# A recurrent layer, a local attention and experts on one core: the first attention in another order, query-key halves through one bank

## The chip, the cores and the metric

The kernel runs as one program on one core of a Trainium2 chip. The metric is device microseconds of one execution, lower is better; a kernel's time is the median of several executions. The profile is one further execution.

## The reference

Four blocks follow one another. Only the first and the second matter here.

```python
# block 1, "L0_attn": a selective state-space recurrence over 4 x 2048 rows of 256
xz = einsum('bld,ed->ble', hidden_states, in_proj_w); x, z = split(xz)
u = silu(conv(x) + conv_b); x_dbl = einsum('bld,ed->ble', u, x_proj_w)
delta = softplus(einsum('blr,dr->bld', dt_lo, dt_proj_w) + dt_proj_b)
h = exp(d_t * A) * h + (d_t * u_t) * b_t; y_t = einsum('bdn,bn->bd', h, c_t)
y = (y + u * D_param) * silu(z); out = einsum('bld,ed->ble', y, out_proj_w)
...
# block 2, "L0_ffn": two layers of attention in windows of 128, then a gated MLP
h = shift_token(x); q, k, v = split(h @ wqkv, 3)          # 8 heads of 64
q = l2norm(q) * qs; k = l2norm(k) * ksc; q, k = rotary_xpos(q, k)
o = local_attention(q, k, v); x = x + o @ wo               # own window and the one before
```

Block 2 reads the normalised input of block 1, not its result, so queries and keys of its first layer are computed while the recurrence runs.

## The kernel before

The program is a row of blocks with a barrier between them: the recurrence (`mamba`), then for two layers `attention` and `gated`, then routing, experts and a last stage. Inside a block each of the five engines has its own list of instructions, written out by hand as calls of small helpers; an engine runs its list in order, and semaphores (`s_...`) hold an instruction back until another engine has counted up to a value. Nothing is scheduled by a tool: the order in the code is the order on the chip.

**Recurrence.** 8192 rows are cut into 16 chunks of 512 (`c`), and a chunk into 16 steps (`n`, four groups of 128 channels by four groups of states). A step has four tiles of 128x512: ScalarE makes the decay (`decay`, L544), VectorE scans (`scan`, L592) and weighs (`weigh`, L603), GpSimd makes the drive (`drive`, L685) and weighs one of the four, TensorE folds the states into `p_acc` (`add_states`, L370). The decays go to four banks `p_h`, so ScalarE is at most one step ahead of VectorE. Beside this, `front(c, n)` on TensorE and ScalarE does the projections of the next chunk `f = c + 1` and the output projection of the chunk before, a portion in each step, through three banks `p_f[0..2]`. Part of it are eight query-key halves per chunk (`queries_keys(f, i)`: TensorE L281 and L283, ScalarE's eviction L417 to one of two buffers `qs`, SP's store `store_qk`), at TensorE's steps 5 to 14 and ScalarE's 6 to 15; the halves 3 and 5 use bank 0 and the others bank 1. Half 3 waits on TensorE until ScalarE has evicted the last delta projection (`s_rl`, L461); `add_states` of the step is queued behind it. The output projection (L308) is evicted in three parts (L477, L479).

**First attention.** 64 tiles of 128 rows (`t`), eight heads in two halves A and B of four. In the round of tile `t` the engines also prepare tile `t + 2` (`f`). ScalarE copies its ready queries and keys to the bank `p_qk` (`bring`, L1069) and squares them (L1075). VectorE multiplies them by the rotation tables (`rotate`, L1178 to L1183) and sums the squares per head (L1187, L1189). GpSimd takes the power -1/2 of the sums (L1237), adds the rotated halves (L1239), scales keys (L1245) and makes the next table (L1227). TensorE turns queries and keys (`turn_qk`, L930), computes scores of a half (`scores`, L948), turns probabilities (`turn_prob`, L965), weighs values (L978) and projects (`project`, L987; it comes in two parts); `values` (L918) are made for tile `t + 2`. VectorE takes the row minima of negated scores (`maxima`, L1148), scales the exponentials of ScalarE (L1045) by the inverse sums (`normalise`, L1131 and L1135), copies half of the turned probabilities (L1166) and adds the residual (L1158). Both halves of scores share the bank pair `p_s`, both halves of turned probabilities `p_t`. The second attention (`made` false) runs the same helpers in another branch.

Of the kernel before, what the change touches and what calls it, by code (L numbers as in the profile page):

```python
# [14 lines left out]
P = 128  # L15
# [129 lines left out]
def mamba(nc, ctx, A, rows, x_in, ssm_out, qk_d, ident, mhalf, zrow):  # L145
# [67 lines left out]
    with nc.Block() as block:  # L213
        @block.tensor
        def _(pe):
# [23 lines left out]
            def convolve(f, q):  # L239
                if q < 3:  # L240
                    pe.wait_ge(s_xr, 4 * f + q + 2)
                else:
                    pe.wait_ge(s_u, 4 * f + 1)
                for i in range(WC):
# [20 lines left out]
            def queries_keys(f, i):  # L265
# [4 lines left out]
                elif i == 3:  # L270
                    pe.wait_ge(s_rl, 4 * f + 4)
                elif i == 4:
                    pe.wait_ge(s_qe, 8 * f + 3)
                elif i == 6 and f > 1:
                    pe.wait_ge(s_so, 3 * (f - 2) + 3)
                elif i == 6:
                    pe.wait_ge(s_qe, 8 * f + 5)
                elif i > 0:
                    pe.wait_ge(s_qe, 8 * f + (i if i != 5 else 4))
                k = 0 if i in (3, 5) else 1  # L280
                pe.matmul(p_f[k][:], xT[:, 0, 1 + j * P:1 + (j + 1) * P], w_qk[:, 0, n * INNER:(n + 1) * INNER], start=True,  # L281
                          stop=False)
                pe.matmul(p_f[k][:], xT[:, 1, j * P:(j + 1) * P], w_qk[:, 1, n * INNER:(n + 1) * INNER], start=False,  # L283
                          stop=True).then_inc(s_qk, 1)

            def out_proj(e, j):

                part = max(j - 1, 0)
                if j == 0:
                    pe.wait_ge(s_yz, 4 * e + 4)  # L290
                    if e + 2 < NC:
                        pe.wait_ge(s_rl, 4 * (e + 2) + 3)
                    elif e + 2 == NC:
                        pe.wait_ge(s_zr, 4 * (NC - 1) + 3)
                    else:
                        pe.wait_ge(s_so, 3 * (e - 1) + 2)
                elif j == 2:
                    pe.wait_ge(s_so, 3 * e + 1)
                elif j == 3:
                    if e + 2 < NC:  # L300
                        pe.wait_ge(s_qe, 8 * (e + 2) + 5)
                    elif e + 2 == NC:
                        pe.wait_ge(s_qe, 8 * NC)
                    else:
                        pe.wait_ge(s_so, 3 * e)
                o = D if j == 1 else 0
                for q in range(Q):
                    ins = pe.matmul(p_f[(2, 2, 1)[part]][:, o:o + D], sz[e % 2][:, q, j * P:(j + 1) * P], w_out[:, q, :],  # L308
                                    start=(q == 0), stop=(q == Q - 1))
                if j > 0:  # L310
                    ins.then_inc(s_op, 1)

            def in_z(f, q):
                if q == 0 and f > 1:
                    pe.wait_ge(s_so, 3 * (f - 2) + 2)
                elif q == 0:
                    pe.wait_ge(s_rl, 4 * f + 3)
                elif q == 1:
                    pe.wait_ge(s_qe, 8 * f + 6)
                else:  # L320
                    pe.wait_ge(s_zr, 4 * f + q - 1)
                project(2 - 2 * (q % 2), DI + q * P, s_inz)

            def front(c, n):
# [5 lines left out]
                elif n in (1, 2, 3, 4) and here:  # L330
                    convolve(f, n - 1)
                elif n == 5 and here:
                    x_proj(f)
                    queries_keys(f, 0)
# [4 lines left out]
                elif n in (8, 9, 10, 11):  # L339
                    if c > 0:  # L340
                        out_proj(c - 1, n - 8)
                    if here and n < 11:
                        queries_keys(f, n - 5)
                    elif here:
                        in_z(f, 0)
                elif n == 12 and here:
                    in_z(f, 1)
                    queries_keys(f, 6)
                elif n == 13 and here:
                    in_z(f, 2)  # L350
                    in_z(f, 3)
                elif n == 14:
                    if 0 < f <= NC:
                        queries_keys(f - 1, 7)
                    if here:
                        turn(f)
# [33 lines left out]
        def _(act):  # L390
# [22 lines left out]
            def queries_keys(f, i):  # L413
# [3 lines left out]
                act.activation(qs[i % 2][:], p_f[0 if i in (3, 5) else 1][:], ACT.Copy).then_inc(s_qe, 1)  # L417
# [7 lines left out]
            def in_z(f, q):  # L425
                if q == 0 and f > 1:
                    act.wait_ge(s_op, 3 * (f - 1))
# [42 lines left out]
            def out_proj(e, part):  # L470
                if part == 0 and e > 0:
                    act.wait_ge(s_st, 32 * e)
                elif part == 1:
                    act.wait_ge(s_st, 32 * e + 16)
                act.wait_ge(s_op, 3 * e + part + 1)
                if part == 0:
                    act.activation(so[:].rearrange("p j d -> p (j d)"), p_f[2][:], ACT.Copy).then_inc(s_so, 1)  # L477
                else:
                    act.activation(so[:, part - 1], p_f[3 - part][:, 0:D], ACT.Copy).then_inc(s_so, 1)  # L479

            def front(c, n):
                if n in (3, 5) and c >= -1:
                    silus(c, (n - 3) // 2)
                if n in (10, 11, 12) and c > 0:
                    out_proj(c - 1, n - 10)
                if n == 13 and c + 2 < NC:
                    norm(c + 2)
                f = c + 2 if n > 14 else c + 1
                if n == 15 and 0 < f <= NC:
                    queries_keys(f - 1, 7)  # L490
                if f < 0 or f >= NC:
                    return
                if n in (0, 1):
                    in_x(f, 2 * n)
                    in_x(f, 2 * n + 1)
# [2048 lines left out]
```

## Time and profile before

| | us |
|---|---|
| median of 3 runs | 6289.21 (6281.97 to 6293.22) |
| the profiled execution, its own time | 6288.68 |
| its span, first to last instruction | 6287.0 |
| TensorE busy (matmuls) | 5223.2 (83%) |
| VectorE busy | 4310.6 (69%) |
| GpSimd busy | 3317.9 (53%) |
| ScalarE busy | 2927.4 (47%) |

The shares are averages over stages with different limits. The recurrence ends near 1947 us and the first attention near 2990; the rest of the span is the first gated stage, the second attention and gated stage, and the experts. What a change in a stage is worth is read from that stage: from its busy times, from what ends an engine's idle time, and from the timeline of one of its periods.

### The profile page before, as it was taken

The page shows a single profiled execution, that of the slowest core. Times are in us where ns is not written, and L with a number is a line of the kernel's source. Part 1 is how long each engine was busy: PE and PEld are TensorE (multiplying, and loading weights), DVE is VectorE, ACT ScalarE, POOL GpSimd, SP SyncE. Part 2 cuts the span into 40 slices and gives each one's busy share as a digit, 9 for nine tenths or more (in the row PEclk, how much of TensorE's full clock was granted, in tenths as well). Part 3 has the DMA queues.
Part 4 walks back from the last instruction along what each step waited for, and adds up shares of the span by engine and source line. Part 5 has one row for each costly group of instructions (what it writes and reads, how often), then busy time and mean ns, then how long its engine had stood idle before and what let it go on. Part 6 is the DMA issues. An engine that isn't in the chain of part 4 may idle for free. (4 is left out here: it accounts for less than half of the span.)

```text
span 6287.0 us, 79736 instructions
## 1 busy us (share of the span) xinstructions
PE 5223.2 (83%) x25900; PEld 3063.5 (49%) x25900; DVE 4310.6 (69%) x8814; ACT 2927.4 (47%) x6218; POOL 3317.9 (53%) x1922
## 2 busy tenths in 40 slices
PE   7777777777765888887999899999899967786878
PEld 2222222223213666665555566666555544444755
DVE  4999999999996788787333678777633354552349
ACT  5766767767764666665111355555411122221233
POOL 5988888988885444443111344444311145654424
PEclk9889889889877999999999999999999988988988
DMA  6555555555542222221221111111111152333856
GB/s 149 138 140 138 143 136 143 144 130 145 148 116 72 80 78 86 81 76 61 65 58 46 46 35 35 35 33 33 53 51 51 44 177 87 108 96 87 221 174 191
DMA packets 530737, 617.26 MB, mean 98 GB/s; under 512 B 76465, under 2 KB 406149, under 8 KB 526228
## 3 DMA queue, kind: packets, MB, share of 16 engines
q1 hardware_dynamic: 493524, 590.78, 34.3%
q10 hardware_dynamic: 9152, 19.19, 0.9%
q0 software_dynamic: 27648, 2.19, 0.4%
q8 instruction: 210, 3.44, 0.2%
q14 instruction: 203, 1.66, 0.1%
HBM read 429.41 MB, written 251.91 MB: 108 GB/s over the span
## 5 line engine op out<-in xcount | busy, mean ns | idle before, releaser
L685 POOL TENSOR_TENSOR db<-durep,brep 128x2048 f32<-128x2048 f32 x256 | 1160.1, 4532 | 227.2 <-DVE p_h L592 215.4
L1237 POOL TENSOR_TENSOR rn<-n,mhalf 128x16 f32<-128x16 f32 x128 | 375.1, 2931 | 1033.0 <-DVE n L1189 1033.0
L544 ACT ACTIVATE p_h<-dlrep,am 128x512 f32<-128x512 f32 x1024 | 703.0, 691 | 184.5 <-DVE hh L603 159.5
L592 DVE TENSOR_TENSOR_SCAN p_h<-p_h,hlast,db 128x512 f32<-128x512 f32 x576 | 717.7, 1277 | 0.0
L370 PE MATMUL p_acc<-hh,fold 128*32 128x512 f32 x2048 | 296.6, 653 | 297.5 <-DVE hh L603 296.5
L603 DVE TENSOR_TENSOR hh<-p_h,crep 128x512 f32<-128x512 f32 x768 | 515.5, 671 | 0.0
L2000 POOL DMA_INDIRECT dispatched<-xe,idx x384 | 378.4, 986 | 257.5 <-DVE idx L1950 146.9
L1056 ACT ACTIVATE probT<-p_t 128x512 f32<-128x512 f32 x256 | 153.0, 598 | 657.0 <-PE p_t L965 657.0
L978 PE MATMUL p_o<-probT,v 128*64 128x128 f32 x4096 | 404.8, 279 | 63.5 <-DVE probT L1166 60.2
L1535 POOL TENSOR_TENSOR grstd<-grstd,mhalf 128x4 f32<-128x4 f32 x32 | 32.6, 1019 | 791.1 <-DVE grstd L1462 791.1
L978 PEld LDWEIGHTS p_o<-probT,v 128*64 128x64 f32 x4096 | 343.0, 136 | 151.6 <-DVE probT L1166 90.6
L1715 PE MATMUL rp_h<-rxT,ws 128*128 128x512 f32 (+1 forms) x384 | 234.7, 767 | 128.9 <-DVE sh L1960 69.4
L1499 DVE SCALAR_TENSOR_TENSOR ghid<-p_a,b,gg 128x512 f32<-128x512 f32 x160 | 120.1, 751 | 321.1 <-ACT gg L1446 321.1
L1135 DVE TENSOR_SCALAR probA<-probA,rden 128x256 f32<-128x256 f32 x512 | 330.2, 705 | 4.7 <-DVE rden L1131 0.2
L673 POOL TENSOR_TENSOR hh<-hs,crep 128x512 f32<-128x512 f32 x256 | 327.2, 1278 | 2.6 <-DVE hs L592 2.6
L227 PE MATMUL p_f<-mxT,w_in 128*128 128x512 f32 x512 | 287.8, 704 | 31.6 <-ACT mxT L411 26.6
L1446 ACT ACTIVATE gg<-p_g,b 128x512 f32<-128x512 f32 x160 | 110.0, 687 | 437.6 <-PE p_a L1389 437.6
L948 PE MATMUL p_s<-qkT 64*128 64x128 f32 x4096 | 300.0, 286 | 10.1 <-DVE nb L1148 4.5
L1239 POOL TENSOR_TENSOR rot_cos<-rot_cos,rot_sin 128x1024 f32<-128x1024 f32 x128 | 302.2, 2361 | 0.0
L1389 PE MATMUL p_g<-ghT,w 128*128 128x512 f32 x640 | 301.8, 594 | 0.0
L1389 PE MATMUL p_a<-ghT,w 128*128 128x512 f32 x640 | 300.7, 592 | 0.0
L592 DVE TENSOR_TENSOR_SCAN hs<-p_h,hlast,db 128x512 f32<-128x512 f32 x192 | 244.8, 1275 | 75.0 <-ACT p_h L544 74.2
(266 smaller groups left out, 11915.9 us busy)
## 6 DMA issues: line engine op xcount, KB each, us to landing
dlrep<-delta_rows SPq DMA_DIRECT2D x256, 256.0 KB
durep<-drive_rows SPq DMA_DIRECT2D x256, 256.0 KB
ew<-in_L_ffn_w SPq DMA_DIRECT2D x192, 176.0 KB
first_queries_keys<-qs SPq DMA_DIRECT2D x128, 256.0 KB, 3.1
qk<-first_queries_keys SPq DMA_DIRECT2D x64, 512.0 KB, 3.8
brep<-bc_rows SPq DMA_DIRECT2D x64, 256.0 KB
crep<-bc_rows SPq DMA_DIRECT2D x64, 256.0 KB
delta_rows<-dl SPq DMA_DIRECT2D x64, 256.0 KB
```

The lines of the kernel that those rows point to most:

```text
L544: act.activation(p_h[:, (i % BANKS) * CH:(i % BANKS + 1) * CH], dlrep[use % 2][:, j], ACT.Exp, scale=am[:, q, j, g:g + 1]).then_inc(s_ex, 1)
L592: dve.tensor_tensor_scan(out=state, data0=bank, data1=db[s % 2][:, j], initial=0.0 if first else hlast[:, i % TILES:i % TILES + 1], op0=AL ...
L603: dve.tensor_tensor(out=hh[s % 2][:, j], in0=p_h[:, (i % BANKS) * CH:(i % BANKS + 1) * CH], in1=crep[c % 2][:, s % NG], op=ALU.mult).then_ ...
L673: pool.tensor_tensor(out=hh[s % 2][:, 0], in0=hs[s % 2][:], in1=crep[c % 2][:, s % NG], op=ALU.mult).then_inc(s_hp, 1)
L685: pool.tensor_tensor(out=db[s % 2][:], in0=durep[use % 2][:], in1=brep[c % 2][:, g:g + 1, :].to_broadcast([P, 4, CH]), op=ALU.mult).then_i ...
L948: ins = pe.matmul(p_s[:, at:at + P], here[g * DK:(g + 1) * DK, c:c + P], there[g * DK:(g + 1) * DK, INNER + c:INNER + c + P], start=True, ...
L978: ins = pe.matmul(p_o[(h % 2) * DK:(h % 2 + 1) * DK, (h // 2) * P:(h // 2 + 1) * P], vv[u][:, h * DK:(h + 1) * DK], probT[:, j, w, :], sta ...
L1135: ins = dve.tensor_scalar(prob[half][:, j], prob[half][:, j], rden[:, h:h + 1], None, ALU.mult)
L1237: pool.tensor_tensor(out=rn[k][:], in0=n2[k][:], in1=mhalf[:], op=ALU.pow).then_inc(s_rn, 1)
L1239: pool.tensor_tensor(out=rc[:], in0=rc[:], in1=rsn[:], op=ALU.add).then_inc(s_rot, 1)
L1389: ins = pe.matmul(dst[:], w1[:, f, o + j * P:o + (j + 1) * P], hT[:, f, :], start=(f == 0), stop=(f == DH - 1))
L2000: pool.indirect_dma_start(out=xb_d, out_offset=bass.IndirectOffsetOnAxis(ap=idx[c % 2][:, j, m:m + 1], axis=0), in_=xe[c % NX3][:, j], in_ ...
```

## The change

In the recurrence all query-key halves go through bank 1. Half 0 is made in step 1 and evicted in step 2; half 1 in 6 and 7, half 2 in 7 and 9, halves 3 to 7 in steps 9 to 13 with their evictions one step later. A convolution that uses bank 1 gets a wait for the eviction of half 0. The output projection is evicted as two tiles of 128x512. The norm of chunk `c + 2` moves on ScalarE from step 13 to step 11, and the stores on SP are put in the order of the new evictions. In the attention the branch `made` (the first layer) gets an order of its own on TensorE, ScalarE, VectorE and GpSimd, and the sums of squares (`square_sums`) move from the end of `rotate` to the next round. The helpers' work is the same.

```diff
             def queries_keys(f, i):
...
-                elif i == 3:
-                    pe.wait_ge(s_rl, 4 * f + 4)
...
+                if i == 0:
+                    pe.wait_ge(s_xr, 4 * f + 4)
+                elif i == 1:
+                    pe.wait_ge(s_u, 4 * f + 3)
+                else:
+                    pe.wait_ge(s_qe, 8 * f + i)
...
             def out_proj(e, half):
+                if e > 0 or half > 0:
+                    act.wait_ge(s_st, 32 * e + 16 * half)
+                act.wait_ge(s_op, 2 * e + half + 1)
+                act.activation(so[:].rearrange("p j d -> p (j d)"), p_f[2 - 2 * half][:], ACT.Copy).then_inc(s_so, 1)
...
+            store_qk(0, 0)
             spread_bc(0)
-            for i in range(5):
-                store_qk(0, i)
+            store_qk(0, 1)
             store_delta(0, 0)
             spread_delta(0, 0)
-            store_qk(0, 5)
-            store_qk(0, 6)
+            store_qk(0, 2)
+            store_qk(0, 3)
             store_xn(1)
...
+            for f in range(NT):
+                if made:
+                    add_halves(f)
+                    inverse_norm(f)
+                    scale_keys(f)
+                    if f + 2 < NT:
+                        scale_table(f + 2)
+                    query_scale(f)
```

ScalarE's order in the first attention: all four exponentials of A now stand ahead of the copy of the output (`turn_out`), and the copy of turned A stands between the second and the third exponential of B.

VectorE in the first attention, one round, before, from the last maximum of half B on (`nb` is the maximum, `xo` the result of the tile before):

```order
L1148 ISA nb 128x1
L1131 RECIPROCAL rden<-den_0 128x4
L1135 TENSOR_SCALAR probA<-probA,rden 128x256 x4
L1166 COPY probT<-p_t 128x512
L1158 TENSOR_TENSOR xo_0<-p_o,res_0 128x256
L1131 RECIPROCAL rden<-den_0 128x4
L1135 TENSOR_SCALAR probB<-probB,rden 128x256 x4
L1178 TENSOR_TENSOR rot_cos<-p_qk,tab_0 128x1024
L1181 TENSOR_TENSOR rot_sin<-p_qk,tab_0 128x16x32
L1183 TENSOR_TENSOR rot_sin<-p_qk,tab_0 128x16x32
L1187 TENSOR_REDUCE n_0<-sq 128x16
L1189 TENSOR_SCALAR n_0<-n_0 128x16
```

After, from the last maximum of half A to the first of half B:

```order
L1128 ISA nb 128x1
L1171 TENSOR_REDUCE n_0<-sq 128x16
L1173 TENSOR_SCALAR n_0<-n_0 128x16
L1111 RECIPROCAL rden<-den_0 128x4
L1115 TENSOR_SCALAR probA<-probA,rden 128x256 x4
L1128 ISA probB,nb<-p_s,msk,qsc_0 128x256
```

The sums of squares and the scaling of half A now stand between the two sets of maxima; before, the sums stood behind the rotation and the scaling behind both sets. After, from the last maximum of half B on:

```order
L1128 ISA nb 128x1
L1146 COPY probT<-p_t 128x512
L1138 TENSOR_TENSOR xo_0<-p_o,res_0 128x256
L1111 RECIPROCAL rden<-den_0 128x4
L1115 TENSOR_SCALAR probB<-probB,rden 128x256 x4
L1158 TENSOR_TENSOR rot_cos<-p_qk,tab_0 128x1024
L1161 TENSOR_TENSOR rot_sin<-p_qk,tab_0 128x16x32
L1163 TENSOR_TENSOR rot_sin<-p_qk,tab_0 128x16x32
L1146 COPY probT<-p_t 128x512
```

The copy of half A follows the maxima of B directly, and the copy of half B ends the round.

TensorE in the first attention, one round, before (`p_s` scores, `p_o` weighted values or projection, `p_v` turned input or values):

```order
L948 MATMUL p_s<-qkT_0 128x128 x8
L900 MATMUL p_v<-ident,hx_0 128x128 x2
L978 MATMUL p_o<-probT,v_0 64x128 x8
L948 MATMUL p_s<-qkT_0 128x128 x8
L987 MATMUL p_o<-wo,oT 128x256 x2
L918 MATMUL p_v<-wqkv,hT 128x512 x2
L965 MATMUL p_t<-ident,probA 128x128 x8
L987 MATMUL p_o<-wo,oT 128x256 x2
L930 MATMUL p_t<-ident,rot_cos 128x128 x8
```

After:

```order
L919 MATMUL p_s<-qkT_0 128x128 x8
L871 MATMUL p_v<-ident,hx_0 128x128 x2
L949 MATMUL p_o<-probT,v_0 64x128 x8
L919 MATMUL p_s<-qkT_0 128x128 x8
L889 MATMUL p_v<-wqkv,hT 128x512 x2
L936 MATMUL p_t<-ident,probA 128x128 x8
L958 MATMUL p_o<-wo,oT 128x256 x4
L901 MATMUL p_t<-ident,rot_cos 128x128 x8
```

The first two matmuls of the projection moved behind the turning of half A, to the other two.

TensorE in the recurrence, steps 7 to 9 of a chunk, before (`xd` delta projection, `w_qk` query-key half, `fold` the states):

```order
L262 MATMUL p_f<-xd,w_dt 128x512 x2
L281 MATMUL p_f<-w_qk,mxT 128x512
L283 MATMUL p_f<-w_qk,mxT 128x512
L370 MATMUL p_acc<-hh,fold 32x512 x4
L308 MATMUL p_f<-w_out,sz 128x256 x4
L281 MATMUL p_f<-w_qk,mxT 128x512
L283 MATMUL p_f<-w_qk,mxT 128x512
L366 MATMUL p_acc<-uu,skipw 128x512
L370 MATMUL p_acc<-hh,fold 32x512 x4
```

After:

```order
L264 MATMUL p_f<-xd,w_dt 128x512 x2
L278 MATMUL p_f<-w_qk,mxT 128x512
L280 MATMUL p_f<-w_qk,mxT 128x512
L349 MATMUL p_acc<-hh,fold 32x512 x4
L295 MATMUL p_f<-w_out,sz 128x256 x4
L345 MATMUL p_acc<-uu,skipw 128x512
L349 MATMUL p_acc<-hh,fold 32x512 x4
```

The query-key half between the first output projection and the fold of step 8 is gone from there; it is made in step 9.

## Rows read from the trace of the kernel before

**Rows 1.** Windows by stage: start:end length, busy us (instructions) per engine, clock, DMA.
```profile
86.00:1947.00 1861.00, 1410.90 (x4452) 517.97 (x4451) 1724.89 (x1996) 1278.42 (x2524) 1631.04 (x674) 0.87 0.56 136
1947.00:2990.00 1043.00, 820.22 (x6557) 618.91 (x6555) 795.00 (x2190) 610.24 (x1539) 476.52 (x322) 0.98 0.26 79
```

**Rows 2.** Timeline of DVE, first attention, one tile: start, us, instruction [idle before <-releaser].
```profile
2314.55 0.47 DVE L1148 CUSTOM_DVE_ANT_0 probA<-p_s,msk,qsc 128x256 f32<-128x256 f32 x1
...
2317.62 0.48 DVE L1148 CUSTOM_DVE_ANT_0 probB<-p_s,msk,qsc 128x256 f32<-128x256 f32 x1 [1.38 <-PE p_s L948]
...
2319.45 2.40 DVE L1135 TENSOR_SCALAR probA<-probA,rden 128x256 f32<-128x256 f32 x4
2323.17 0.69 DVE L1166 COPY probT<-p_t 128x512 f32<-128x512 f32 x1 [1.32 <-PE p_t L965]
2324.06 0.42 DVE L1158 TENSOR_TENSOR xo<-p_o,res 128x256 f32<-128x256 f32 x1 [0.20 <-PE p_o L987]
...
2324.61 1.14 DVE L1135 TENSOR_SCALAR probB<-probB,rden 128x256 f32<-128x256 f32 x4
...
2328.00 1.21 DVE L1187 TENSOR_REDUCE n<-sq 128x16 f32<-128x1024 f32 x1
...
2329.32 0.69 DVE L1166 COPY probT<-p_t 128x512 f32<-128x512 f32 x1
2329.93 0.48 DVE L1148 CUSTOM_DVE_ANT_0 probA<-p_s,msk,qsc 128x256 f32<-128x256 f32 x1
```

**Rows 3.** Timeline of PE, the same tile.
```profile
2314.68 1.58 PE L978 MATMUL p_o<-probT,v 128*64 128x128 f32 x16 [0.89 <-DVE probT L1166]
2316.30 1.16 PE L948 MATMUL p_s<-qkT 64*128 64x128 f32 x16
2317.39 1.13 PE L987 MATMUL p_o<-wo,oT 128*128 128x256 f32 x4
2318.36 1.88 PE L918 MATMUL p_v<-wqkv,hT 128*128 128x512 f32 x4
2322.00 1.06 PE L965 MATMUL p_t<-ident,probA 128*128 128x128 f32 x8 [1.76 <-DVE probA L1135]
2322.90 1.03 PE L987 MATMUL p_o<-wo,oT 128*128 128x256 f32 x4
2324.12 1.06 PE L930 MATMUL p_t<-ident,rot_cos 128*128 128x128 f32 x8 [0.19 <-DVE probT L1166]
...
2328.74 0.44 PE L900 MATMUL p_v<-ident,hx 128*128 128x128 f32 x2
```

**Rows 4.** Timeline of POOL, the same tile.
```profile
2314.11 2.93 POOL L1237 TENSOR_TENSOR rn<-n,mhalf 128x16 f32<-128x16 f32 x1 [7.79 <-DVE n L1189]
...
2319.93 1.04 POOL L1245 TENSOR_TENSOR rot_cos<-rot_cos,rn 128x512 f32<-128x512 f32 x1
2320.93 0.77 POOL L1227 TENSOR_TENSOR tab<-base,fac 128x256 f32<-128x256 f32 x1
```

**Rows 5.** Timelines of POOL and DVE in the prologue of the recurrence.
```profile
25.73 1.02 POOL L646 TENSOR_TENSOR nrs<-nrs,mhalf 128x4 f32<-128x4 f32 x1 [15.25 <-DVE nrs L576]
...
25.84 0.86 DVE L622 TENSOR_SCALAR skipw<-ident,dpar 128x128 f32<-128x128 f32 x4
```

**Rows 6.** Waits from 200 to 1900 us: total us, times, longest.
```profile
DVE hs L592 <- ACT p_h L544: 100.8, 62, 3.0
```

**Rows 7.** Timelines of DVE, PE, ACT and DVE in one chunk of the recurrence.
```profile
695.17 1.28 DVE L592 TENSOR_TENSOR_SCAN hs<-p_h,hlast,db 128x512 f32<-128x512 f32 x1 [2.09 <-ACT p_h L544]
...
738.22 2.07 PE L281 MATMUL p_f<-w_qk,mxT 128*128 128x512 f32 x2 [3.98 <-ACT dl L461]
...
742.09 0.60 ACT L417 ACTIVATE qs<-p_f 128x512 f32<-128x512 f32 x1 [3.93 <-PE p_f L283]
...
743.63 1.28 DVE L592 TENSOR_TENSOR_SCAN hs<-p_h,hlast,db 128x512 f32<-128x512 f32 x1 [2.85 <-ACT p_h L544]
```

**Rows 8.** Line 417 (ACT's eviction of query-key halves): idle before it, us, times.
```profile
  DMA first_queries_keys<-qs: 10.7, 2
```

More of the change, by code:

```diff
@@ L307, in out_proj @@
                 for q in range(Q):
-                    ins = pe.matmul(p_f[(2, 2, 1)[part]][:, o:o + D], sz[e % 2][:, q, j * P:(j + 1) * P], w_out[:, q, :],
-                                    start=(q == 0), stop=(q == Q - 1))
-                if j > 0:
+                    ins = pe.matmul(p_f[2 - 2 * half][:, (j % 2) * D:(j % 2 + 1) * D],
+                                    sz[e % 2][:, q, j * P:(j + 1) * P], w_out[:, q, :], start=(q == 0), stop=(q == Q - 1))
+                if j % 2 == 1:
@@ L341, in front @@
                         out_proj(c - 1, n - 8)
[L342 to L356, printed above, removed]
+                    if here and n > 8:
+                        queries_keys(f, n - 6)
+                elif n in (12, 13) and here:
+                    in_z(f, 2 * n - 24)
+                    in_z(f, 2 * n - 23)
+                    queries_keys(f, n - 6)
+                elif n == 14 and here:
+                    turn(f)
                 elif n == 15 and here:
@@ L468, in softplus, with out_proj @@
                 act.activation(e, e, ACT.Ln, bias=one[:]).then_inc(s_ln, 1)
[L470 to L479, printed above, removed]
+            def out_proj(e, half):
+                if e > 0 or half > 0:
+                    act.wait_ge(s_st, 32 * e + 16 * half)
+                act.wait_ge(s_op, 2 * e + half + 1)
+                act.activation(so[:].rearrange("p j d -> p (j d)"), p_f[2 - 2 * half][:], ACT.Copy).then_inc(s_so, 1)
             def front(c, n):
@@ L559, in _ @@
                     front(c, n)
-            for part in range(3):
-                out_proj(NC - 1, part)
+            for half in range(2):
+                out_proj(NC - 1, half)
         @block.vector
@@ L1196, in _ @@
                 now, f = 0 <= t < NT, t + 2
-                if t >= 1:
-                    turn_prob(t - 1, 1)
-                if now:
-                    maxima(t, 0)
-                if now and made:
-                    maxima(t, 1)
-                    normalise(t, 0)
-                    turn_prob(t, 0)
-                elif now:
-                    normalise(t, 0)
-                    maxima(t, 1)
-                if t >= 1:
-                    residual(t - 1)
-                if now and not made:
-                    turn_prob(t, 0)
-                if now:
-                    normalise(t, 1)
-                if f < NT:
-                    rotate(f)
+                if made:
+                    if now:
+                        maxima(t, 0)
+                    if 0 <= t + 1 < NT:
+                        square_sums(t + 1)
+                    if now:
+                        normalise(t, 0)
+                        maxima(t, 1)
+                        turn_prob(t, 0)
+                    if t >= 1:
+                        residual(t - 1)
+                    if now:
+                        normalise(t, 1)
+                    if f < NT:
+                        rotate(f)
+                    if now:
+                        turn_prob(t, 1)
+                else:
+                    if t >= 1:
+                        turn_prob(t - 1, 1)
+                    if now:
+                        maxima(t, 0)
+                        normalise(t, 0)
+                        maxima(t, 1)
+                    if t >= 1:
+                        residual(t - 1)
+                    if now:
+                        turn_prob(t, 0)
+                        normalise(t, 1)
+                    if f < NT:
+                        rotate(f)
+                        square_sums(f)
         @block.gpsimd
```

204 lines of the change are left out of this document (103 added, 101 removed).

## The prediction

> **What bounds the kernel now.** I began with the page's shares and found none near 100%, so I cut the span by stage. The first view is the table of windows: the recurrence takes 86 to 1947 us, the first attention 1947 to 2990 [rows 1]. The diff changes these two stages alone; the second attention runs the same helpers by the branch that keeps the old order. The later stages are taken as unchanged.
>
> In the **first attention** VectorE works 795 of 1043 us and TensorE 820, ScalarE 610 and GpSimd 477 [rows 1]: no engine is full, so engines wait for each other in turn. The second view is therefore the timeline of one tile. It repeats exactly: maxima of half A start at 2314.55 and again at 2329.93, **15.38 us a tile** [rows 2], 64 tiles in the stage. VectorE stands still three times in it: 1.38 us for the scores of half B (TensorE may write them only when the maxima of A have read the bank), 1.32 us for the turned probabilities of half A, and 0.20 us for the output projection [rows 2]. A fourth loss hides in a busy row: the four scalings of half A took 2.40 us, those of half B, same shape, 1.14 [rows 2]. During the slow ones GpSimd ran the key scaling (2319.93, 1.04 us) and the next table (2320.93, 0.77 us) [rows 4]; during the fast ones it ran nothing. The reader is to see that VectorE's tile is 15.38 - 1.38 - 1.32 - 0.20 - 1.26 = 11.22 us of work and 4.16 of waiting.
>
> TensorE's row of the same tile [rows 3]: from turning the queries and keys (2324.12) to the end of turning the input (2329.18) it runs 5.06 us without a pause; then, taking each start to the next start, weighted values B 1.62, scores B 1.09, project 0.97 + 1.03, values 1.88, turned A 0.90. Together 12.55 us. It runs at the high clock level (0.98 granted [rows 1]).
>
> In the **recurrence** VectorE works 1725 of 1861 us, GpSimd 1631 [rows 1]: VectorE's scans bound it, and only its idle time can be won. That was 100.8 us in the 1700 us between 200 and 1900, waiting for ScalarE's decays [rows 6]. One chunk shows where: 2.09 us at 695.17, behind a pair of SiLUs and their table loads (there are two such pairs a chunk), and 2.85 us at 743.63 [rows 7]. The last is a ring of waits: ScalarE stands 3.93 us at the eviction of a query-key half (742.09) for TensorE, and TensorE had stood 3.98 us (738.22) for ScalarE's last delta eviction, after which its matmul ran at the low clock level, 2.07 us [rows 7].
>
> **The change, part by part.**
>
> *Attention, VectorE order.* The sums of squares of the next tile and the scaling of half A now stand between the two sets of maxima. The sums (1.32 us from 2328.00 to 2329.32 [rows 2]) and the scaling cover the 1.38 us for scores B, since scores take 1.09 to 1.16 [rows 3] and start as soon as maxima A are done. Maxima B (about 1.6 us: 1.83 from 2317.62 to 2319.45 less the reciprocal [rows 2]) stand between scaling A and its copy, where 1.32 us were idle: TensorE's turning takes 1.06 [rows 3], so that wait is covered too. Nothing is added or removed on VectorE: the same instructions move. If the cover failed, 1.38 and 1.32 us a tile would come back.
>
> *Attention, GpSimd order.* The adding of halves now runs right after the rotation, under copies, maxima and sums; the power starts only after the sums, that is about 1.6 + 1.3 = 2.9 us into the tile, just as scaling A begins. Power 2.93 and key scaling 1.04 [rows 4] end near 7.0 us; the table follows, then the small query scale. The slow scaling of A is back to 1.14 us if the power does not hinder VectorE. The trace shows no scaling under this power. The nearest row is in the prologue: a power of 128x4 ran from 25.73 for 1.02 us, and four scalings of 128x128 ran inside it, 0.86 us together, 277 to 280 ns each [rows 5]. So the extra cost is bounded by 0 and by the whole power and what follows it (rival 1); I take 0, the row of the same operation.
>
> The Trainium skill, page "SBUF — State Buffer", section "Who interferes with whom", says that VectorE in its two-port mode and GpSimd exclude each other, the first to issue keeping the shared pair for its whole instruction. By that rule the 2.93 us power would block scaling A, and the tile would be that of rival 1. The trace agrees for the key scaling and the table, and disagrees for the power of rows 5.
>
> *Attention, TensorE order.* Both halves of the projection stand together behind the turning of A, and values ahead of it. What is late next? The residual on VectorE now waits for: weighted values B 1.62, scores B 1.09, values 1.88, turning A 0.90, projection 0.97 + 1.03 [rows 3], a hand-over of 0.13 (2323.93 to 2324.06 [rows 2, 3]). From there VectorE runs residual, scaling B and rotation, 3.94 us (2324.06 to 2328.00), and the copy of B, 0.69 [rows 2], with a second hand-over of the same 0.13 to weighted values B of the next tile. This closes a loop: 7.49 + 0.13 + 3.94 + 0.69 + 0.13 = **12.38 us**. TensorE alone needs 12.55 by its rows, a little less when its groups follow one another, since ends overlap then (scores B is 1.16 long, and the next group starts after 1.09 [rows 3]). VectorE alone needs 11.22. The keys on GpSimd are ready near 7.0, TensorE asks for them near 7.6: hidden, with 0.5 us to spare. ScalarE's queue gets the same instructions; turning A's copy stands between its exponentials, and it is 610 of 1043 us busy now [rows 1], about 9.5 of 12.4 then. SP issues the same loads, each two tiles ahead; a load queued behind the store of a tile still has over one tile of time. I take 12.40: (15.38 - 12.40) x 63 periods = **188 us saved**. Bounds: 12.0 (all hand-overs and tails overlap) gives 213, 13.6 (each of six exchanges between engines 0.2 us later) gives 112.
>
> *Recurrence.* Query-key halves move to one bank and are evicted a step behind their making; the output projection goes in two evictions of 512 columns instead of three; the norm moves two steps ahead. TensorE no longer waits in step 8 for the last delta eviction with the states' fold queued behind it, so the ring of rows 7 opens. Per chunk the idle time for decays is 100.8 / 14.6 = 6.9 us (a chunk is 1861/16 = 116 us), of which 2 x 2.09 stay with the SiLUs; 2.7 can go. Fifteen chunks carry such work: 41 us. Upper bound 3.93 a chunk, the eviction's whole stand [rows 7], 59 us; lower bound 0. ScalarE loses one short eviction a chunk, hidden.
> The prologue pays: the store of the third half is now queued on SP behind the eight spreads of the first delta, and with two buffers ScalarE's fifth eviction waits for it, ahead of the first decay. Such waits cost 10.7 us in two places before [rows 8]; both shrink, a longer one comes. Bounds -10 and +10; I take +4. Recurrence: **-37 us**.
>
> *Sum.* The profiled execution took 6288.7 us (span 6287.0), the median of the runs 6289.2; they are the same to 0.01%. 6288.7 - 188 - 37 = **6064 us**.
>
> **The rivals.**
> 1. *The power blocks scaling A (slower).* If the power holds VectorE off as key scaling and table do, the first scaling ends after the power (near 6.1 instead of 3.5), the next waits for the keys, the next for the table, as the 1.04 and 0.77 us rows did [rows 4]; scaling A ends near 8.3 instead of 4.2, and the loop through TensorE grows by about 3.9 to 16.3 us: 63 x 0.92 = 58 us more, less 37: 6310. It decides for slower once the block costs over 2.98 + 37/63 = 3.6 us a tile. For it: 2.40 against 1.14. Against it: rows 5. If only the first scaling waits, the tile is near 15.1 and the time 6234.
> 2. *A later link.* The exponentials, fed by the copy of queries and keys that waits for the rotation, or scaling B meeting the table, hold the loop a further 1.0 us: tile 13.4, 63 x 1.98 = 125, time 6127.
> 3. *The recurrence does not gain*: the stall moves to another eviction; 6288.7 - 188 + 4 = 6105. For it: ScalarE still makes the same evictions in the same steps.
>
> **How the numbers follow.** Forecast (12.0 to 13.0 us a tile, 20 to 55 us in the recurrence): 0.74, about 6020 to 6120. Rival 2: 0.12. Rival 3: 0.04. Rival 1: 0.06 in full, 0.04 in part. Range 6020 to 6160: it holds the forecast, rivals 2 and 3 and the bound of 13.6 us, and leaves out rival 1 and what is beyond. About 0.2% is what a measurement of this kernel can tell from no change. Faster: 0.74 + 0.12 + 0.04 + part of rival 1 = 0.92; slower 0.06; within 0.2%: 0.02.
>
> **What would show it.** Right: maxima A repeat every 12.0 to 13.0 us; VectorE's wait for scores B and for turned A gone from the waits, a new one of about 1 us at the residual for the projection; all eight scalings near 350 ns; TensorE near full in the stage. In the recurrence the wait of the query-key eviction for TensorE nearly gone, the 2.09 us behind the SiLUs still there. Wrong: scalings of over 1 us under the power, or a tile over 13.6 us.

## The result and the profile after

The changed kernel took **6061.09 us** (median of 8 runs, 6039.26 to 6077.24), the kernel before 6290.3 beside it (8 runs): a ratio of 0.9639, interval 0.9622 to 0.9656. The profiled execution took 6046.02 us (span 6044.3), 15 below that median, so the stages add up to more than the medians do:

| stage | before, us | after, us | difference |
|---|---|---|---|
| start to the first scan | 86.7 | 94.4 | +7.7 |
| first scan to last scan | 1853.0 | 1806.8 | -46.2 |
| 64 tiles of the first attention, first to last start | 969.8 | 778.9 | -190.9 |
| all else | 3377.5 | 3364.2 | -13.3 |

Of the last row, 4.2 us lie at the two ends of the attention, which the diff also reorders (last scan to first tile 50.9 to 48.9 us, last tile to the first matmul of the gated stage 38.2 to 36.1). The other 9 lie in stages that the diff leaves alone.

The windows of the two stages, columns as in [rows 1]:

```profile
94.00:1908.00 1814.00, 1386.86 (x4451) 504.15 (x4451) 1721.92 (x1996) 1275.89 (x2511) 1623.81 (x672) 0.88 0.57 139
1908.00:2757.00 849.00, 801.22 (x6558) 621.86 (x6556) 712.77 (x2191) 599.14 (x1538) 466.83 (x322) 0.97 0.31 97
```

TensorE now works 801 of 849 us in the attention (820 of 1043 before), VectorE 713 instead of 795: the difference is scalings that no longer stand still. VectorE's timeline of one tile, beside [rows 2]:

```profile
2321.36 0.48 DVE L1128 CUSTOM_DVE_ANT_0 probA<-p_s,msk,qsc 128x256 f32<-128x256 f32 x1
...
2322.99 1.21 DVE L1171 TENSOR_REDUCE n<-sq 128x16 f32<-128x1024 f32 x1
...
2324.52 1.14 DVE L1115 TENSOR_SCALAR probA<-probA,rden 128x256 f32<-128x256 f32 x4
2325.58 0.48 DVE L1128 CUSTOM_DVE_ANT_0 probB<-p_s,msk,qsc 128x256 f32<-128x256 f32 x1
...
2327.20 0.68 DVE L1146 COPY probT<-p_t 128x512 f32<-128x512 f32 x1
2328.93 0.42 DVE L1138 TENSOR_TENSOR xo<-p_o,res 128x256 f32<-128x256 f32 x1 [1.05 <-PE p_o L958]
...
2332.86 0.68 DVE L1146 COPY probT<-p_t 128x512 f32<-128x512 f32 x1
2333.69 0.48 DVE L1128 CUSTOM_DVE_ANT_0 probA<-p_s,msk,qsc 128x256 f32<-128x256 f32 x1
```

The tile takes 2333.69 - 2321.36 = **12.33 us** instead of 15.38. Both waits of [rows 2] are gone, the scaling of A takes 1.14 instead of 2.40, and one wait of note is left, 1.05 us for the projection. GpSimd and TensorE in the same tile, beside [rows 4] and [rows 3]:

```profile
2324.48 2.93 POOL L1229 TENSOR_TENSOR rn<-n,mhalf 128x16 f32<-128x16 f32 x1 [1.41 <-DVE n L1173]
2327.56 1.04 POOL L1244 TENSOR_TENSOR rot_cos<-rot_cos,rn 128x512 f32<-128x512 f32 x1
2328.56 0.73 POOL L1224 TENSOR_TENSOR tab<-base,fac 128x256 f32<-128x256 f32 x1
```

```profile
2321.47 1.58 PE L949 MATMUL p_o<-probT,v 128*64 128x128 f32 x16
2323.12 1.16 PE L919 MATMUL p_s<-qkT 64*128 64x128 f32 x16
2324.21 1.98 PE L889 MATMUL p_v<-wqkv,hT 128*128 128x512 f32 x4
2326.03 1.04 PE L936 MATMUL p_t<-ident,probA 128*128 128x128 f32 x8
2326.91 1.89 PE L958 MATMUL p_o<-wo,oT 128*128 128x256 f32 x8
2328.81 1.06 PE L901 MATMUL p_t<-ident,rot_cos 128*128 128x128 f32 x8
2329.80 1.58 PE L949 MATMUL p_o<-probT,v 128*64 128x128 f32 x16
```

The power starts within 0.1 us of the scaling of A and does not slow it. TensorE's groups follow each other without an idle time, so its row looks like the bound now; the experiments on what bounds the tile try this.

VectorE's waits in the recurrence from 200 to 1900 us (total, times, longest), beside [rows 6], and the idle time before ScalarE's eviction of query-key halves:

```profile
DVE hs L561 <- ACT p_h L513: 61.7, 41, 2.4
DVE sz L578 <- PE p_acc L349: 15.2, 13, 2.1
```

```profile
  DMA first_queries_keys<-qs: 14.5, 2
  PE p_f L280: 12.9, 5
```

The wait for decays fell from 100.8 to 61.7 us. The evictions' waits for TensorE were 67.8 us in 31 places before and are 12.9 in 5; their wait for a store's DMA grew from 10.7 [rows 8] to 14.5. Summed by step from VectorE's timeline (idle time before each instruction, mean of chunks 1 to 14), the idle time of a chunk is:

| step | 0 | 4 | 6 | 8 | 10 | 11 | others | sum |
|---|---|---|---|---|---|---|---|---|
| before | 0.92 | 2.03 | 2.06 | 0.52 | 2.28 | 0.55 | 0.25 | 8.62 |
| after | 0.16 | 2.03 | 2.06 | 1.12 | 0 | 0.25 | 0.02 | 5.64 |

### The profile page after: what moved, and what is told of

Read it like the earlier page. It is cut to its first block and busy times, and to the rows that moved or that the text cites. A ratio compares the mean times of both kernels' runs of the same rounds, so it can differ in the third digit from the quotient of the medians.

```text
span 6044.3 us, 79989 instructions
## 1 busy us (share of the span) xinstructions
PE 5176.2 (86%) x25900; PEld 3051.5 (50%) x25900; DVE 4225.1 (70%) x8814; ACT 2911.9 (48%) x6202; POOL 3305.3 (55%) x1922
## 5 line engine op out<-in xcount | busy, mean ns | idle before, releaser
L349 PE MATMUL p_acc<-hh,fold 128*32 128x512 f32 x2048 | 315.6, 692 | 343.1 <-DVE hh L572 341.6
L349 PEld LDWEIGHTS p_acc<-hh,fold 128*32 128x32 f32 x2048 | 42.4, 114 | 560.7 <-DVE hh L572 537.3
L919 PE MATMUL p_s<-qkT 64*128 64x128 f32 x4096 | 299.3, 286 | 12.6 <-DVE nb L1128 4.8
L1429 PE MATMUL p_y<-w,ghid 128*128 128x256 f32 x1280 | 284.8, 382 | 0.0
L919 PEld LDWEIGHTS p_s<-qkT 64*128 64x128 f32 x4096 | 250.1, 188 | 65.9 <-DVE nb L1128 42.5
```

Of the source, the lines that this page charges most:

```text
L349: ins = pe.matmul(p_acc[32 * j:32 * j + 32, :], fold[:], hh[s % 2][:, j], start=False, stop=(g == NG - 1), skip_group_check=True)
L919: ins = pe.matmul(p_s[:, at:at + P], here[g * DK:(g + 1) * DK, c:c + P], there[g * DK:(g + 1) * DK, INNER + c:INNER + c + P], start=True, ...
```

## The experiments

Tiles below are medians over the 63 periods of the first attention. Most runs are single executions, while the changed kernel's own executions spread over 38 us, so they are read from the tile and the scans and not from the whole time. Where a run carries two edits, they lie in the two stages and each is read from its stage.

**Each part alone.** `rec_only` is the changed kernel with the old attention, `att_only` the old kernel with the new attention.

```diff
 # rec_only, in attention()
-                        square_sums(t + 1)
...
+                    maxima(t, 1)
+                    normalise(t, 0)
+                    turn_prob(t, 0)
 # att_only, in mamba()
-                pe.wait_ge(s_qe, 8 * f + i)
+                elif i == 3:
+                    pe.wait_ge(s_rl, 4 * f + 4)
```

> The recurrence's part alone; the attention as before. If the two parts add up as the stages of the two traces say (first scan 86.7 to 94.4, scans 1853.0 to 1806.8 us), the time falls by 38 us to about 6252, and the first attention keeps 15.38 us a tile. Rival: part of the 38 us came from the attention (the next block's loads and code); then less than 30 us.

> The attention's part alone; the recurrence as before. The 64 tiles at 12.33 instead of 15.38 us give 63 x 3.05 = 192 us, so about 6098, with scans as before. Rival: the tile needs the recurrence's new last steps; then the tile differs from 12.33.

Beside 6279.03 us of the kernel before, `rec_only` took 6238.96 (ratio 0.9945, 0.9928 to 0.9962) and `att_only` 6084.92 (0.9693, 0.9676 to 0.9709): -40 and -194 us. Tiles were 15.38 and 12.33, scans 1805.9 and 1855.5 us. The parts do not touch each other: the product of the two ratios is 0.9640, and both together gave 0.9639.

**One engine's old order put back, the rest of the change kept** (in these diffs the calls of a branch stand in one line, without their conditions).

```diff
 # pool_old
-                    add_halves(f); inverse_norm(f); scale_keys(f); scale_table(f + 2); query_scale(f)
+                    scale_table(f + 1); inverse_norm(f); add_halves(f); query_scale(f); scale_keys(f)
 # pe_old
-                        values(f); turn_prob(t, 0); project(t - 1, 0); project(t - 1, 1)
+                        project(t - 1, 0); values(f); turn_prob(t, 0); project(t - 1, 1)
 # dve_old
-                    maxima(t, 0); square_sums(t + 1); normalise(t, 0); maxima(t, 1); turn_prob(t, 0); ...; rotate(f); turn_prob(t, 1)
+                    turn_prob(t - 1, 1); maxima(t, 0); maxima(t, 1); normalise(t, 0); turn_prob(t, 0); ...; rotate(f); square_sums(f)
 # act_old
-                    exps(t, 0, (2, 3)); turn_out(t - 1); ...; exps(t, 1, (0, 1)); turn_prob(t, 0); exps(t, 1, (2, 3)); turn_qk(t + 1); values(f)
+                    turn_out(t - 1); exps(t, 0, (2, 3)); ...; exps(t, 1, (0, 1, 2, 3)); turn_prob(t, 0); values(f); turn_qk(t + 1)
```

> The changed kernel with GpSimd's old order in the first attention (table, power, add, query scale, keys). If GpSimd's order carries the gain through the keys: turning 1.0, weighted values A 1.5, turning B 1.0, scores A 1.1, maxima A 1.63, sums 1.33, power 2.93, add 2.36, query scale 0.25, keys 1.04, hand-overs 0.3 close a loop of about 14.5 us a tile, +137 us. The keys' scaling then runs beside the scaling of half B and slows it to about 2 us. If GpSimd's order is only a convenience, the tile stays at 12.3 to 12.5.

> The changed kernel with TensorE's old order in the first attention (first half of the projection ahead of the values). ScalarE's copy of the output ends at 2324.5, TensorE would ask for it at 2324.2: 0.3 us a tile, 12.3 to 12.7 us, at most +20 us. If instead the order of TensorE carries the gain, the tile goes back to over 14 us.

> The changed kernel with VectorE's old order in the first attention (maxima A, maxima B, scaling A, copy A, ... sums after the rotation). VectorE's own work is 11.22 us; the waits for scores B (1.38) and for turned A (1.32) come back: 13.9 us a tile, +99 us, and the scaling of half A stays fast (1.14), since GpSimd keeps its new order. If the gain lay in GpSimd's order alone, the tile stays under 13.

> The changed kernel with ScalarE's old order in the first attention (the copy of the output between the exponentials of A, the copy of turned A behind all of B). ScalarE waits at the output's copy until weighted values B are done, the last two exponentials of A are about 0.45 us later and the scaling of A with them; VectorE has 1.05 us to spare at the residual. 12.3 to 12.6 us a tile, at most +17 us. If ScalarE's order carries the gain: over 13.

| put back | tile, us | expected | time of the run |
|---|---|---|---|
| nothing | 12.33 | | 6046.02 |
| GpSimd's order | 16.64 | 14.5 | 6297.75 |
| TensorE's order | 13.08 | 12.3 to 12.7 | 6088.93 |
| VectorE's order | 17.34 | 13.9 | 6344.09 |
| ScalarE's order | 12.89 | 12.3 to 12.6 | 6079.47 |

The first row is the profiled execution of the changed kernel; beside the others the kernel before took 6279.03 us (GpSimd's and TensorE's) and 6281.63 (VectorE's and ScalarE's). All four came out dearer than expected: each order is needed, and the new orders of the other three with VectorE's or GpSimd's old one are worse than the kernel before (15.38). `pool_old` shows why the sum of 14.5 fell short. GpSimd, VectorE and TensorE of one tile:

```profile
2347.05 2.93 POOL L1229 TENSOR_TENSOR rn<-n,mhalf 128x16 f32<-128x16 f32 x1 [9.07 <-DVE n L1173]
2349.95 2.35 POOL L1233 TENSOR_TENSOR rot_cos<-rot_cos,rot_sin 128x1024 f32<-128x1024 f32 x1
...
2352.84 1.04 POOL L1244 TENSOR_TENSOR rot_cos<-rot_cos,rn 128x512 f32<-128x512 f32 x1
```

```profile
2352.04 2.00 DVE L1115 TENSOR_SCALAR probB<-probB,rden 128x256 f32<-128x256 f32 x4
```

```profile
2354.10 1.07 PE L901 MATMUL p_t<-ident,rot_cos 128*128 128x128 f32 x8 [2.74 <-issue]
2355.09 2.86 PE L949 MATMUL p_o<-probT,v 128*64 128x128 f32 x16
2357.89 1.40 PE L936 MATMUL p_t<-ident,probB 128*128 128x128 f32 x8
```

The keys come late by the chain foreseen and slow the scaling of B to 2.00 us. TensorE stands 2.74 us for them. The turning that follows takes its usual 1.07 us, but then the weighted values take 2.86 instead of 1.58 and the turning of B 1.40 instead of 1.09, 1.6 us that the sum did not hold. The window around them has a granted clock of 0.65 (third number from the end), where the stage of the changed kernel has 0.97:

```profile
2354.00:2357.80 3.80, 3.70 (x24) 3.32 (x24) 2.46 (x4) 1.51 (x2) 0.62 (x1) 0.65 0.65 211
```

Two neighbouring tiles of the same run show that the clock is the cause. TensorE stands 2.73 us in both and the other engines work equally long, but one tile keeps the full clock (1.00) and the other does not (0.90):

```profile
2442.08:2457.13 15.05, 12.25 (x104) 9.55 (x102) 12.06 (x34) 9.32 (x25) 7.40 (x5) 1.00 0.25 71
2457.13:2473.77 16.64, 13.84 (x104) 10.96 (x102) 12.06 (x34) 9.32 (x25) 7.40 (x5) 0.90 0.31 104
```

In 14 of the 63 tiles the clock stays full; their median is 15.05 us. So 1.6 of the 2.1 us over the sum of 14.5 are the clock, and 0.55 stay open.

In `dve_old` TensorE stands 2.40 us in every tile. In most tiles the same group then takes 2.7 to 2.9 us at the lower clock, scores B come late and the wait for them is 2.6 to 2.9 us instead of 1.38; the tiles at full clock take 16.11 us. The sum of 13.9 had left out two things that make up the difference to 16.11: the wait of the residual for the projection, which stays (1.07), and one small instruction that grew by 1.13:

```profile
2376.97 1.30 DVE L1173 TENSOR_SCALAR n<-n 128x16 f32<-128x16 f32 x1
...
2378.19 0.68 DVE L1146 COPY probT<-p_t 128x512 f32<-128x512 f32 x1
```

This is the clamp of the sums from below; it takes 0.17 us elsewhere. GpSimd's adding of halves ran from 2375.90 to 2378.25 beside it. In `pe_old` TensorE stands 0.48 us for the copy of the output ahead of the values, the residual is 0.53 later in the tile, and the scaling of B another 0.34 later behind exponentials that ScalarE holds back for turned A. In `act_old` the scaling of A waits 0.42 us for the exponentials of A, and TensorE waits 0.13 us for that scaling and 0.26 for ScalarE's copy of turned A.

**What holds the scaling back.** `table_first` puts one more GpSimd instruction beside the scaling of A, just ahead of the power.

```diff
                     add_halves(f)
+                    pool.wait_ge(s_n2c, f + 1)
+                    if f + 2 < NT:
+                        scale_table(f + 2)
                     inverse_norm(f)
                     scale_keys(f)
-                    if f + 2 < NT:
-                        scale_table(f + 2)
```

> The changed kernel with one move on GpSimd: the next table (0.73 us) waits for the sums and runs ahead of the power, so it starts where the power did, beside the scaling of half A. If a multiplication on GpSimd holds VectorE's scaling back and the power does not, one scaling of half A takes about 0.9 to 1.1 us instead of 0.35 under the table, and the others 0.35 under the power; the tile grows to about 12.8 to 12.9, because the keys come 0.75 us later (ready 2329.35, asked for at 2328.81). If the slow scalings of before had another cause, all four take 0.35.

VectorE's scaling of A and GpSimd beside it, in one tile:

```profile
2267.34 1.62 DVE L1115 TENSOR_SCALAR probA<-probA,rden 128x256 f32<-128x256 f32 x4
```

```profile
2267.30 0.72 POOL L1224 TENSOR_TENSOR tab<-base,fac 128x256 f32<-128x256 f32 x1 [1.85 <-DVE n L1173]
2267.98 2.98 POOL L1229 TENSOR_TENSOR rn<-n,mhalf 128x16 f32<-128x16 f32 x1
```

The first scaling took 0.83 us beside the table, the other three 0.35 each beside the power; the tile became 13.07, above the 12.8 to 12.9 expected, as TensorE waits not only 0.48 us for the keys but also 0.10 for the slowed scaling. So a multiplication of 128x256 holds a scaling back and this power does not, in the same place of the same kernel.

**What bounds the tile.** An addition over SBUF tiles (128x512) is put on VectorE in three places; one kernel turns only the queries, so it leaves out half of the turning on TensorE. Their recurrence edits are in the diffs too.

```diff
 # dup_slack_evict_same, dup_power_ring, dup_loop_wait_back: ahead of residual / maxima(t, 1) / normalise(t, 1)
+                        dve.tensor_tensor(out=spare[:], in0=mf, in1=mf, op=ALU.add)
 # half_turn_silu_out: first attention, f > 0
-                for c in range(2 * INNER // P):
+                for c in range(2 * INNER // P if f == 0 or not made else INNER // P):
 # dup_slack_evict_same: ScalarE evicts half i in the step in which TensorE makes it (halves 4 to 7 likewise)
                     dt_proj(f, 2)
+                    queries_keys(f, 2)
                 elif n == 9:
                     dt_proj(f, 3)
-                    queries_keys(f, 2)
+                    queries_keys(f, 3)
 # dup_loop_wait_back: TensorE, step 8
-                    if here and n > 8:
+                    if here and n == 8:
+                        pe.wait_ge(s_rl, 4 * f + 4)
+                    elif here:
                         queries_keys(f, n - 6)
 # dup_power_ring: TensorE, half 2 moves from step 7 to step 8
-                    queries_keys(f, n - 5)
+                    if n == 6:
+                        queries_keys(f, 1)
...
-                    if here and n > 8:
+                    if here and n == 8:
+                        pe.wait_ge(s_rl, 4 * f + 4)
+                    if here:
                         queries_keys(f, n - 6)
 # half_turn_silu_out: ScalarE
-                        act.activation(u_at(f, q)[:], ..., ACT.Silu, bias=cb[:, q:q + 1])
+                        act.activation(u_at(f, q)[:], ..., ACT.Identity, bias=cb[:, q:q + 1])
...
-                    act.activation(z, z, ACT.Silu).then_inc(s_sz, 1)
-                if f > 0 or half > 0:
-                    act.preload_act_table_set("natural_log_exp_and_others")
+                    act.activation(z, z, ACT.Copy).then_inc(s_sz, 1)
```

> Two edits in stages that do not touch, read from the stages. Attention: one VectorE addition of 128x512 more (about 0.68 us), between the copy of half A and the residual, where VectorE is idle 1.05 us. If the loop through TensorE bounds the tile, 12.33 stays and the idle time shrinks to about 0.4; if VectorE's busy time counts, 12.9 to 13.0. Recurrence: query-key halves 2 to 7 are evicted in the step in which they are made. If the step's delay opened the ring, VectorE's idle time in steps 8 to 11 goes from 1.4 back to about 4.5 us a chunk, +45 us; if the freed TensorE wait opened it, +0 to 10 us; if the ring needs both links, +0 to 15 us.

> Two edits in stages that do not touch, read from the stages. Attention: the same additional VectorE instruction (128x512, about 0.68 us) between the residual and the scaling of half B. If the loop residual, scaling B, rotation, copy B, weighted values B bounds the tile, it grows by about 0.5 to 0.6 to 12.85 to 12.95, +35 us; if TensorE's row alone bounds it, 12.33 to 12.45. Recurrence: TensorE gets back in step 8 its wait for the last delta eviction ahead of the fold, and nothing else. If that wait held the ring shut, VectorE's idle time in steps 8 to 11 goes from 1.4 to about 4.5 us a chunk, +45 us; if the delay of the evictions opened it, +0 to 10 us.

> Two edits in stages that do not touch, read from the stages; both leave out work. Attention: TensorE turns only the queries, not the keys (4 of 8 turnings, about 0.45 us less, outside the loop through the residual). If that loop bounds the tile as tightly as TensorE's row, 12.2 to 12.3 us; if TensorE's row alone, 11.9. Recurrence: the SiLUs are left out (plain copies in their place), and their table loads with them. If these cause VectorE's idle time of 2 x 2.05 us a chunk, it goes, -55 to -65 us in the stage; if the convolutions do (ScalarE waits for TensorE there), most of it stays.

> Two edits in stages that do not touch, read from the stages. Recurrence: query-key half 2 is made on TensorE in step 8, behind the wait for the last delta eviction and ahead of the fold, as half 3 was before; ScalarE's order stays. TensorE's wait alone (run dup_loop_wait_back) gave back 1.2 us a chunk of the 3.2 gained. If the rest lies in ScalarE standing for a half whose matmul starts only after its own eviction, that stand is again about 3.9 us, VectorE's idle time in steps 8 to 11 goes from 1.4 to 4.0 to 4.6 us a chunk and the scans take 1845 to 1855 us; if the rest lies in the other moves (output in two evictions, norm in step 11), the scans stay at about 1822. Attention: the additional VectorE addition of 128x512 stands behind the scaling of half A, beside GpSimd's power. Beside the key scaling it took 1.35 us, alone 0.68. If the power holds nothing back: 0.68 and a tile of 12.3 to 12.5 us; if it holds additions back: about 1.8 us.

In the idle time ahead of the residual the addition took 1.35 us, and behind the scaling of A 0.69; in both places the tile stayed at **12.33**. Between residual and scaling B it took 0.68, and the tile became **12.70**, with 0.30 us of idle time on TensorE ahead of weighted values B; a growth of 0.5 to 0.6 had been expected. The same work costs nothing in one place and 0.37 us in another: busy time does not count, the path does. With four turnings less TensorE has 0.43 us less work, but the tile fell only to **12.10**, between the two values expected, and then TensorE waits 0.10 us ahead of weighted values B. So TensorE's row bounds the tile at 12.33 and the loop through the residual comes 0.23 us behind it.

The addition's two durations, first beside the key scaling, then beside the power (VectorE, then GpSimd, of `dup_slack_evict_same` and of `dup_power_ring`):

```profile
2522.68 1.35 DVE L1194 TENSOR_TENSOR spare<-msk 128x512 f32<-128x512 f32 x1
```

```profile
2522.44 1.04 POOL L1249 TENSOR_TENSOR rot_cos<-rot_cos,rn 128x512 f32<-128x512 f32 x1
2523.44 1.18 POOL L1229 TENSOR_TENSOR tab<-base,fac 128x256 f32<-128x256 f32 x1
```

```profile
2261.11 0.69 DVE L1193 TENSOR_TENSOR spare<-msk 128x512 f32<-128x512 f32 x1
```

```profile
2260.02 2.93 POOL L1235 TENSOR_TENSOR rn<-n,mhalf 128x16 f32<-128x16 f32 x1 [1.26 <-DVE n L1178]
```

**The ring of the recurrence.** VectorE's waits for decays from 200 us to 1900 (2160 in the first), in the order `dup_slack_evict_same`, `dup_loop_wait_back`, `dup_power_ring`, `half_turn_silu_out`:

```profile
DVE hs L563 <- ACT p_h L515: 310.8, 102, 6.6
```

```profile
DVE hs L563 <- ACT p_h L515: 78.1, 44, 2.6
```

```profile
DVE hs L564 <- ACT p_h L516: 88.5, 60, 2.8
DVE sz L581 <- PE p_acc L352: 0.9, 3, 0.3
```

```profile
DVE hs L559 <- ACT p_h L511: 51.2, 29, 3.0
```

Evicting halves in the step in which they are made costs far more than any theory had: the scans take 2072.5 us (+266), because ScalarE, a step ahead of VectorE, then stands 356.6 us in 80 places for matmuls that are queued behind the fold of the step before. TensorE's wait for the delta alone gives back 78.1 - 61.7 = 16.4 us of wait (scans 1822.4, +15.6), between the +45 and the 0 to +10 expected. The whole ring, with a half behind that wait, gives back 26.8 of the 39.1 us gained: step 10 idles 1.84 us a chunk again, where 2.28 had been, and ScalarE stands 2.13 to 3.93 us a time for the half. But the scans take only 1817.6 (+10.8), since half 2 has left step 7 and the wait for `p_acc` in step 8 falls from 15.2 to 0.9 us. Both numbers that I had put on this run missed: neither +40 nor the +16 of the wait alone. The rest of the 39.1, 12 us of wait for decays in steps 9 to 11, belongs to the other moves, and so does the gain of step 0, which is a wait for the fold (`p_acc`) and is not in the 39.1. None of these moves was tried alone, so which of them it is stays open.

Without the SiLUs the idle time of steps 4 and 6 is gone (0 instead of 2.03 and 2.06), so the SiLUs with their table loads are its cause; but the scans take 1802.7 us, hardly less. The edit took away the load of the table set that serves the decays and the logarithm of the softplus alike, and ScalarE now loads a table for each in turn, as its timeline shows:

```profile
833.23 1.04 ACT L443 ACTIVATE du<-du 128x1024 f32<-128x1024 f32 x1
834.29 1.28 ACT L445 ACT_TABLE_LOAD   x1
835.59 1.15 ACT L445 ACTIVATE du<-du,one 128x1024 f32<-128x1024 f32 x1
...
838.00 1.28 ACT L511 ACT_TABLE_LOAD   x1
```

The idle time moved to steps 8, 9 and 11 (1.49, 0.85, 2.80).

**The stores ahead of the recurrence.** `pro` changes the order on SP alone.

```diff
             store_delta(0, 0)
+            store_qk(0, 2)
+            store_qk(0, 3)
+            store_qk(0, 4)
             spread_delta(0, 0)
-            store_qk(0, 2)
-            store_qk(0, 3)
+            store_qk(0, 5)
             store_xn(1)
-            for i in range(4, 8):
+            for i in (6, 7):
                 store_qk(0, i)
```

> The changed kernel with one move on SP ahead of the recurrence: the stores of the first chunk's halves 2, 3 and 4 stand ahead of the spreads of the first delta instead of behind them. ScalarE's 10.8 us wait for the store at 76.22 goes; the drive on GpSimd (first one done at 80.3) is the next late thing: first scan at 81 to 84 instead of 94.4, 10 to 13 us off, about 6050. If a spread that starts later takes the gain back: first scan 88 to 94, no change.

The wait that the edit is to take away, from ScalarE's timeline of the changed kernel, and then VectorE's first scan in `pro`:

```profile
76.22 0.60 ACT L396 ACTIVATE qs<-p_f 128x512 f32<-128x512 f32 x1 [10.82 <-DMA first_queries_keys<-qs]
```

```profile
85.16 1.22 DVE L561 TENSOR_TENSOR_SCAN hs<-p_h,db 128x512 f32<-128x512 f32 x1 [37.22 <-ACT p_h L513]
```

The first scan starts at 85.16 instead of 94.43, a little short of the 81 to 84 expected; the spreads now start 4.1 us later, which is the likely reason. The last scan ends 7.2 us earlier than in the changed kernel. `pro` took 6038.11 us (5 runs), 0.9626 of the kernel before (0.9613 to 0.9639), against 0.9639 (0.9622 to 0.9656): the lowest ratio of the kernels that leave nothing out. The intervals overlap, so the gain shows in the time of the first scan and not in the whole time.

## Why the prediction was right

- **The sum.** 6288.7 - 188 - 37 = 6064 was forecast; the stages gave -190.9 and +7.7 - 46.2 = -38.5, the median 6061. The profiled execution is lower by 13 us more: 4 at the two ends of the attention, which no term of the sum held, and 9 in stages that the diff leaves alone.
- **The waits on VectorE.** Both went, as worked out: sums and scaling A cover scores B, maxima B cover turned A. `dve_old` shows that this order is what the others rest on.
- **The power.** Taking 0 for it from the row of the prologue [rows 5], a smaller power, decided the sign; rival 1 is out (scalings of 0.35 under it). The Trainium skill, page "SBUF — State Buffer", section "Who interferes with whom", says that VectorE in its two-port mode and GpSimd lock each other out of the shared ports for a whole instruction. This case agrees for a multiplication and an addition of GpSimd beside VectorE's scaling and clamp (0.83 instead of 0.35, 1.30 instead of 0.17). It does not hold for the power. VectorE's addition of two SBUF tiles was held too (1.35 instead of 0.68 beside the key scaling), and it held GpSimd: a query scale of 0.24 us took 0.68 behind it in `dup_loop_wait_back`.
- **What is late next.** The step took the loop through the residual, 12.38, for the tile, beside TensorE's 12.55, which was to shrink. Here it missed: TensorE's row, 12.33, is what binds, and the loop is 12.10. By the rows the loop is 7.33 + 0.13 + 3.93 + 0.68 + 0.05 = 12.12: the four groups and the projection take 7.33 instead of 7.49, and the second hand-over, put at the same 0.13 as the first, is 0.05 in the kernel before (the copy of B ends at 2330.01, weighted values B start at 2330.06). That 12.40 came so near 12.33 is luck in part: the two bounds lie only 0.23 apart, and the wrong one was a little too long. The new wait at the residual, forecast at about 1 us, is 1.05; the keys were to be ready 0.5 us before TensorE asks, and are 0.2 (2328.60, 2328.81).
- **The recurrence.** The 2.09 us behind the SiLUs stayed, as said, and the ring's stall (2.28 in step 10) went. The term was mis-sized: 41 us forecast, 46.2 measured. I had left out the gain in step 0 (0.92 to 0.16) and a loss in step 8 (0.52 to 1.12), where the fold now stands behind half 2.
- **The prologue.** The mechanism (a store queued behind the spreads, an eviction waiting for it ahead of the first decay) is the one seen, 10.8 us at one place; +4 was forecast, within 10 either way, and +7.7 measured. The waits for stores did grow by about the forecast, 3.8 us (10.7 to 14.5); that the first scan comes 7.7 later is more than they explain, and the rest was not followed up.

## What to carry to other kernels

Take the period of a loop apart into one engine's work and its waits, then find for each wait a piece of the same engine's work that may stand there; after that, sum the next loop and the fullest engine before claiming the gain. An order by hand is one design over all engines: any one engine put back cost 0.6 to 5 us a tile. Where an engine runs a step ahead, look for what it waits for in its own step: here, matmuls queued behind the fold of the step before cost 266 us.

## What the runs showed that I had not expected

- An engine's own idle time is not its only price: in most tiles of `pool_old` TensorE's clock fell about 1 us after its stand of 2.7 us, and such a tile took 16.64 us where one at full clock took 15.05. Why 14 of the 63 tiles kept the full clock after the same stand stays open.
- A clamp of 16 elements per partition took 1.30 us instead of 0.17 beside an addition on GpSimd.
- The change itself opened a small stall: half 2 ahead of the fold in step 7 costs about 1.1 us a chunk. Moving it to step 8 without the wait for the delta might avoid that and the ring; it wasn't tried.
